# Fill pieces of the shared product, VectorE's order around routing, and one table product moved to ScalarE in a delta-rule and expert layer

### Which function is being tuned?

```python
# first half: x = x + layernorm(attention(layernorm(x)))
def step(S, inp):
    q_i, k_i, u_i, w_i = inp
    u_i = u_i - w_i @ S
    o_i = q_i @ S + tril(q_i @ k_i.T) @ u_i
    S = S + k_i.T @ u_i
    return (S, o_i)
o = o * rsqrt(mean(o * o) + eps) * onorm_w;  y = o @ Wo
# second half: x = x + layernorm(experts(layernorm(x)))
scores = sigmoid(h @ router_w.T)            # 32 scores, 3 of 8 groups, then top 4
slots_token, slots_w = table(topk_idx, topk_w)   # 80 places for each of 32 experts
Y = (silu(Xp @ W_gate) * (Xp @ W_up)) @ W_down   # Xp = h[slots_token]
out = scatter_add(slots_token, Y * slots_w)
shared = silu(h @ shared_gate.T) * (h @ shared_up.T) @ shared_down.T
return out + shared
```

### What was edited?

Three things. The fill strings of body 8 and body 9 are changed: fewer down pieces ahead of the last round, three of them behind it, the four up pieces of the `E` section (`e`) in body 9 behind `W`; and of the products that only keep PE running, 3 ahead of `O` and 2 of 6 ahead of `H` are gone, and 2 of 3 in the second part. VectorE's order in body 8 is changed: the last residual goes ahead of `route_scores(2, 2)` and `route_groups(2, 2)`, the output sums ahead of `route_best(2, 2)` and `route_weights(2, 2)`, and the scaling of the output ahead of the gate product and of the next scores; `route_weights(4, 2)` and one `hidden_up` come later in the tail. ScalarE's order follows. In the second part the product of the picks with the tile's number is done on ScalarE in 16 pieces, not on VectorE in one.

```diff
 FILLS = {0: ["BGGGGXPPPPPPPPPPPP"],
-         STEPS: ["RWWW", "WWW", "WW", "F", "FF", "F", "F", "FF", "FH", "VV", "V", "VY", "YYY", "EE", "E", "EEOEEE"], STEPS + 1: ["RWWWWWWWWFFFFFFFFHVVVVrYYYYEEEEEEEE"]}
+         STEPS: ["RWWW", "WWW", "WW", "F", "FF", "F", "F", "FF", "FH", "VV", "V", "V", "", "Y", "", "YYYOEEEE"], STEPS + 1: ["RWWWWWWWWeeeeFFFFFFFFHVVVVrYYYYEEEEEEEE"]}
...
-            if s == STEPS - 1:
-                stay_awake(3)
             pe.wait_ge(sums_ready, s + 1)
...
             if s == STEPS - 1:
-                stay_awake(6)
+                stay_awake(4)
             pe.wait_ge(h_ready, s + 1)
...
             take_new(core, 3)
-            if old >= 0:
+            if old >= 0 and s < STEPS:
                 take_shared(old, 1)
             if nxt:
                 take_projection(s + 1, 5)
             take_output(core, 3)
             square_output()
-            if last >= 0:
+            if s == STEPS:
+                take_shared(old, 1)
+            if last >= 0 and s < STEPS:
                 gate_factor(last, 0)
             output_norm(core)
+            if s == STEPS:
+                gate_factor(last, 0)
...
+            residual(core, 3)
             if s == STEPS:
                 route_scores(2, 2)
                 route_groups(2, 2)
-            residual(core, 3)
...
-            if s == STEPS:
-                route_best(2, 2)
-                route_weights(2, 2)
-                route_scores(4, 2)
-            else:
+            if s < STEPS:
                 next_state(core, 3)
             if new:
                 turn_k(s)
             output_sums(core)
+            if s == STEPS:
+                route_best(2, 2)
+                route_weights(2, 2)
             if new:
                 second_times(0)
-            if last >= 0:
+            if last >= 0 and s < STEPS:
                 hidden_gate(last, 0)
             if new:
                 second_times(1)
+            scale_output(core)
             if s == STEPS:
+                hidden_gate(last, 0)
+                route_scores(4, 2)
                 route_groups(4, 2)
-            scale_output(core)
-            if last >= 0:
+            if last >= 0 and s < STEPS:
                 hidden_up(last, 0)
...
         route_best(4, 2)
-        route_weights(4, 2)
         rows_moments(STEPS - 1)
         mean_shift(1, STEPS - 1)
+        hidden_up(STEPS - 2, 0)
         route_scores(6)
         route_groups(6)
         hidden_gate(STEPS - 2, 1)
         rows_residual(STEPS - 1)
         hidden_up(STEPS - 2, 1)
         mean_shift(2, STEPS - 1)
+        route_weights(4, 2)
         route_best(6)
         route_weights(6)
...
-        for n in range(3):
+        for n in range(1):
             te.matmul(ps_g[0][:, :], ident[:, :], sd_w[:, n, :], start=True, stop=True)
...
-        sc_e.activation(fact[:, :, :, 4, :], pick_of[:, :, :, :], ACT.Copy, scale=token[:, 0:1]).then_inc(token_facts, 1)
+        sc_e.activation(fact[:, :, :, 4, :], pick_of[:, :, :, :], ACT.Copy, scale=token[:, 0:1])
+        for n in range(NT):
+            last = sc_e.activation(fact[:, n, :, 3, :], pick_of[:, n, :, :], ACT.Copy, scale=tile_1[:, n:n + 1])
+        last.then_inc(token_facts, 1)
...
         for n in range(3):
-            v.tensor_tensor(fact[:, :, :, n, :], pick_of[:, :, :, :], over_picks(w_part[:, n]), ALU.mult)
-        v.tensor_tensor(fact[:, :, :, 3, :], pick_of[:, :, :, :],
-                        tile_1[:, :].rearrange("p (t a b) -> p t a b", a=1, b=1).to_broadcast([P, NT, TOPK, NE]), ALU.mult).then_inc(facts_ready, 1)
+            last = v.tensor_tensor(fact[:, :, :, n, :], pick_of[:, :, :, :], over_picks(w_part[:, n]), ALU.mult)
+        last.then_inc(facts_ready, 1)
```

More of the change, by code:

```diff
@@ L82, in pieces_of @@
 def pieces_of(body):
-    done = dict.fromkeys("BRrXHOGPWEFVY", 0)
+    done = dict.fromkeys("BRrXHOGPWeEFVY", 0)
+    if body == STEPS + 1:
+        done["e"] = 4
     slots = []
@@ L89, in pieces_of @@
             if 0 <= step_of(body, c) < STEPS:
-                slot.append((c, step_of(body, c), done[c]))
+                slot.append(("E" if c == "e" else c, step_of(body, c), done[c]))
                 done[c] += 1
```

### Where does the old version spend its time?

The page is one execution under the profiler, slowest core; times in us unless marked ns, Lnnn a source line. Parts: engine busy times, 40 slices in busy tenths (PEclk is TensorE's granted clock), DMA queues, the critical chain, the costliest instruction groups (busy, mean ns, idle before and its releaser), DMA issues. The chain is left out here.

```text
span 953.8 us, 30722 instructions
## 1 busy us (share of the span) xinstructions
PE 826.0 (87%) x13480; PEld 626.3 (66%) x13480; DVE 661.4 (69%) x1222; ACT 367.2 (39%) x687; POOL 116.9 (12%) x173
## 2 busy tenths in 40 slices
PE   6884878789999999999999887999989999999910
PEld 5773655676777777687677564666666778888700
DVE  2889599899789789879978979778691222222238
ACT  2734334445535644544553542232321222222215
POOL 2000000000000000000000000000003454445355
PEclk9995889999999999999999977999999999999965
DMA  8301005200201020020020020020177999999386
GB/s 308 96 2 47 3 3 188 89 3 25 68 18 33 3 68 25 25 69 24 4 69 25 3 69 25 2 69 24 58 290 253 361 360 345 345 354 361 77 270 277
DMA packets 49632, 113.09 MB, mean 119 GB/s; under 512 B 8688, under 2 KB 8816, under 8 KB 49504
## 3 DMA queue, kind: packets, MB, share of 16 engines
q1 hardware_dynamic: 44384, 100.70, 29.4%
q0 software_dynamic: 5120, 10.49, 4.9%
HBM read 84.34 MB, written 26.84 MB: 117 GB/s over the span
## 5 line engine op out<-in xcount | busy, mean ns | idle before, releaser
L469 PE MATMUL bank<-xnT,wring 128*128 128x256 f32 x768 | 185.9, 400 | 2.0 <-ACTq L691 1.1
L469 PEld LDWEIGHTS bank<-xnT,wring 128*128 128x128 f32 x768 | 150.9, 200 | 25.6 <-issue 1.4
L597 PE MATMUL bank<-late,ffn_w 128*128 128x256 f32 x480 | 117.0, 393 | 0.0
L1789 DVE TENSOR_TENSOR hid<-ps_g,sg 128x160 f32<-128x160 f32 x32 | 10.4, 325 | 148.8 <-ACT sg L1685 109.1
L597 PEld LDWEIGHTS bank<-late,ffn_w 128*128 128x128 f32 x480 | 90.5, 194 | 14.9 <-issue 1.1
L961 DVE SCALAR_TENSOR_TENSOR cv<-pre,taps,cv 128x1024 f32<-128x1024 f32 x66 | 84.7, 1283 | 4.7 <-ACTq L719 1.3
L1542 POOL MEMSET xgT<- 128x512 f32 x2 | 1.0, 534 | 680.9 <-POOLq L1869 680.9
L1644 PEld LDWEIGHTS ps_g<-xgT,wring 128*128 128x128 f32 x640 | 74.4, 192 | 10.9 <-issue 10.9
L1644 PE MATMUL ps_g<-xgT,wring 128*128 128x128 f32 x640 | 74.8, 275 | 1.3 <-ACT xgT L1675 1.3
L1675 ACT ACTIVATE xgT<-ps_x 128x320 f32<-128x320 f32 x32 | 14.0, 437 | 133.2 <-PE ps_x L1633 128.7
L557 PE MATMUL bank<-wo,o_ch 128*128 128x512 f32 x128 | 60.3, 606 | 1.5 <-DVE o_ch L1121 1.5
(11 more groups left out here) (207 smaller groups left out, 1491.4 us busy)
## 6 DMA issues: line engine op xcount, KB each, us to landing
wring<-in_ffn_W_gate SPq DMA_DIRECT2D x20, 512.0 KB
wring<-in_ffn_W_up SPq DMA_DIRECT2D x20, 512.0 KB
wring<-in_ffn_W_down SPq DMA_DIRECT2D x20, 512.0 KB
x_in<-in_attn_x SPq DMA_DIRECT2D x8, 512.0 KB, 3.7
x_res<-in_attn_x SPq DMA_DIRECT2D x8, 512.0 KB, 4.6
side_rows<-late SPq DMA_DIRECT2D x8, 512.0 KB, 7.1
x_rows<-x SPq DMA_DIRECT2D x8, 512.0 KB, 3.1
h_rows<-h SPq DMA_DIRECT2D x8, 512.0 KB, 4.5
```

Source lines behind the costliest of these rows:

```text
L469: m = te.matmul(bank[:, c * COLS:(c + 1) * COLS], wqkv[:, w, kt, ct * P:(ct + 1) * P], xnT[:, kt, :], start=(kt == 0), stop=(kt == KT - 1))
L597: m = te.matmul(bank[:, c * COLS:(c + 1) * COLS], w[:, kt, ft * P:(ft + 1) * P], hT[:, kt, :], start=(kt == 0), stop=(kt == KT - 1))
```

### What were the times without the change?

| what | before |
|---|---|
| median of 3 runs, us | 953.21 (952.83 to 953.91) |
| profiled execution, us | 955.51 |
| its span, us | 953.8 |
| PE busy | 826.0 (87%) |
| VectorE busy | 661.4 (69%) |
| ScalarE busy | 367.2 (39%) |
| GpSimd busy | 116.9 (12%) |
| granted clock of TensorE, mean | 0.947 |

### Faster or slower?

The kernel now needs 0.52% less time.

| what | before | after |
|---|---|---|
| median of 13 runs each, us | 953.43 (951.39 to 956.3) | 950.27 (944.4 to 952.07) |
| ratio of times, 95% interval | 1 | 0.9948 (0.9933 to 0.9963) |
| profiled execution, its span, us | 955.51, 953.8 | 951.17, 949.4 |
| PE / VectorE / ScalarE busy, us | 826.0 / 661.4 / 367.2 | 818.1 / 659.3 / 371.6 |
| granted clock of TensorE, mean | 0.947 | 0.947 |

The change makes the kernel faster by 0.52%. The ratio times 953.43 is 5.0 us, with an interval of 3.5 to 6.4. The two medians by themselves differ by only 3.2 us; the ratio, with its interval, is the figure on record for the comparison, and this document goes by it. The two profiled spans differ by 4.4 us. Forecast were 4.8 us and 948.6 us, with 946.4 to 951.2 as the range.

A forecast was written before the change was run, and what follows sets the result against it. Between 637 and 723 us PE was taken to wait for short chains set by VectorE's order. First part 2.6 plus second part 2.2 gave 4.8 us less: 948.6 us, range 946.4 to 951.2.

The forecast's parts named there:

- Residual and sums come earlier: Body 8: residual at 639 us, output sums at 644.2, `O` near 645.6 instead of 652.12.
- the forecast's opening: Between 637 and 723 us PE waits for short chains through VectorE, whose order sets them; work ahead counts in full.
- The routing then limits the scaling of the output: Body 8: seven us of routing between sums and scaling become the limit; scaling starts at 652.5 us, not 657.21.
- Part is given back in body 9: Body 9: four `e` pieces go ahead of `F`; its gate product comes at 670.1 us against 672.88, 2.8 earlier.
- The first part's end: End of the first part: 2.6 us earlier, after `route_weights(4, 2)` ahead of the last tile's routing costs a few tenths.
- The tile's product: Second part: VectorE loses a product that held it 2.2 us; ScalarE's 16 pieces, about 4 us, end before PE needs them.
- The stream shifts whole: Experts: table, shared output and store come 2.2 us earlier again; the expert stream keeps its pace and shifts whole.
- The risk of a lower clock: Seven keep-running products fewer: TensorE's clock falls, 14 us of `W` and `F` pieces double, time near 956; slower 0.07.

### Why was the prediction right?

The time fell by 0.52% (0.9948, 0.9933 to 0.9963), 5.0 us; 4.8 us were forecast, and 950.27 us lies in the range of 946.4 to 951.2. **The main cause is in body 8, on PE's way from the last state product to the sums of squares for the output norm (`O`): VectorE's routing was taken out from ahead of the residual and of the output sums, and at the same time PE's fillers were taken out from in front of the products that need them.** That brought the sums of squares from 15.3 to 8.6 us behind the last state update, and the second part's start from 60.1 to 57.5. The first part's change alone measured 3.6 us less (0.9962, 0.9943 to 0.9982). Moving the product of picks and tile number from VectorE to ScalarE gave the rest: 1.7 us less by itself (0.9982, 0.9969 to 0.9996), and 2.1 us less from the second part's start to the store of the shared output.

- *Residual and sums come earlier.* Forecast: residual at 639, sums at 644.2, `O` at 645.6. Measured: 638.64, 643.96 and 645.24. The 6.7 us are won in four places: 0.8 by one filler fewer ahead of the last state product, 1.7 between it and the solve (PE's small products on the residual), 1.9 from there to the output products, 2.3 from these to `O`. Before, PE did not stand idle ahead of the solve: it ran three pieces of the shared down product until 642.4, when the residual had just come. So the forecast's opening, that PE waits there and VectorE's order sets the wait, is only half of it: both halves are needed. With VectorE's new order alone the solve stayed at 642.42 behind the three pieces (before: 642.47), and the second part's start gained 1.1 us. With the moved fills and fewer products that only keep PE running, but VectorE's old order, PE waited 3.99 and 2.86 us for VectorE and the start came 3.2 us later; that kernel took 3.0 us more than before (1.0031). Together they gained 2.6.
- *The routing then limits the scaling of the output.* Forecast 652.5, measured 652.12, with no idle time in front. Of the 6.7 us won at `O`, 4.9 are left at the start of the output projection.
- *Part is given back in body 9.* Forecast: the gate product of the shared expert waits for four up pieces (`e`) that now run ahead of its own, and comes at 670.1. It came at 669.50, and ScalarE waited 2.77 us for PE before it. With the gate pieces ahead of `e`, the turning of the rows for the experts came 2.8 us sooner, which shows the mechanism. The end of the first part gained only 1.0 us of that, as VectorE's routing of the last tile ended last.
- *The first part's end.* Forecast 2.6 us earlier; 2.7 by the distance from the state update, 2.9 by the clock of the two traces. The turning of the rows is 3.2 us earlier, so 0.5 are lost behind it; the forecast had "a few tenths", from the routing weights that were moved there. The end is now VectorE's: its last operation starts with no wait, where before it waited 0.68 us for PE. No run put these weights back alone, so the cause of the 0.5 us is argued.
- *The tile's product.* Forecast 2.2 us; measured 2.1, of which 2.0 remain when the two keep-running products of that stage are put back. ScalarE's 16 pieces took 4.77 us, not about 4, and this cost nothing: the table's products started 2.5 us after their end, and still waited for VectorE.
- *The stream shifts whole.* This was too simple. The store came 5.0 us earlier, the first expert 4.6: PE now waits 1.20 us for the first gather, where before it waited for ScalarE's copy of the shared output. The start of the last expert's down product came 4.9 us earlier (902.32, before 907.26), 4.7 counted from the state update. That it kept so much was in part luck of this execution. In all four profiled kernels with the tile's product on ScalarE PE waits for the first gather (0.92 to 2.72 us), in the four without it never; and in three of those four the clock then fell over the first expert, to 0.74, 0.74 and 0.57.
- *The risk of a lower clock.* In the profiled execution the granted clock stayed 1.00 from 630 to 900 us with seven keep-running products fewer. With them put back the kernel took 2.4 us less than before in place of 5.0: they delayed the sums of squares by 2.1 us and the second part by 0.9. So leaving them out is part of the gain, 0.9 us by the trace; that the times differ by 2.6 is not settled, as the two intervals just overlap.

Open: how much of an execution's time goes to the first expert's wait and clock in each version. Only profiled executions show it, one of each kernel.

### What carries over to other kernels?

When PE waits for a short chain through another engine, look at both queues around that wait: what that engine does before its link, and what PE has queued in front of the product that follows. Here moving either alone gained 1.1 us or lost 3.2, and both together gained 2.6. Then follow the gain to the next limit, and count what the moved filler work delays where it is put down: 6.7 us won at the sums of squares were 4.9 at the output projection, 3.2 at the turning of the rows and 2.6 at the end of the first part.

### What did the runs show of the hardware that I had not expected?

The clock of TensorE fell behind short waits. Where the first expert waited 0.92 us for its gathered rows (the second part's change alone), the granted clock over its products was 0.74, a mix of 1.2 and 2.4 GHz, and its 32 gate and up products took 5.44 us in place of 3.81; behind 2.72 us it was 0.57. There the clock was still 1.00 from 719.3 to 721 us and 0.50 from 721 to 724, so it fell during the products and not in the wait. In the changed kernel's profiled execution a wait of 1.20 us left it at 1.00, while with the gate pieces ahead of `e` a wait of 1.40 us was followed by 0.74. So the wait alone does not tell it. With the fills moved and VectorE's order old, waits and small products (3.99 us idle, then 64 products of 32 columns) were followed by a clock of 0.55 between 642 and 645 us.

The first gather, 80 rows for the first expert, took 5.74 us from issue to landing in the changed kernel, while the early weights still moved:

```profile
712.52 5.74 DMA xg<-h_rows,gidx
```

The DMA share was 0.70 over these 5.74 us; in the kernel before it was 0.35 from the gather's issue (717.61) to the first expert. The slowest gather of the first experts took 5.5 to 7.2 us in the four kernels with the tile's product on ScalarE, and at most 3.2 in three with that stage as before (the first part changed, VectorE's order alone, the fills alone). The Trainium skill (DMA: Bandwidth & Descriptors, Queues, rings and completion order) says that each DMA engine takes turns between its queues packet by packet. By that a gather would share the engines with the loads of weights and be slower beside them. The figures agree with this, and no run here shows the turns themselves. A table that is ready earlier meets more of the weight stream.

The fourth expert's weights are near the limit too: PE waited 1.07 us for them with the first part changed alone, 1.30 with VectorE's order alone, 0.2 in the kernel before and not at all with the whole change.
